# Column sums by narrow matmuls and a shorter lead of the low-rank products, in a graph layer kernel on Trainium2

## The chip, the cores and the metric

The kernel runs on one core of one Trainium2 chip. The metric is the device time of one execution in microseconds. A core has a matrix engine (TensorE, PE in the profile, with its weight loads as PEld), VectorE (DVE), ScalarE (ACT), GpSimd (POOL) and SyncE (SP), which here only issues transfers. Each engine works through its own list of instructions in order and waits on semaphores that others raise. Matmuls read a stationary operand (the weights, loaded ahead) and a moving one, and write PSUM, of which there are eight banks of 128 x 512 fp32.

## The reference

Two layers over 1250 nodes of 512 features, with 21250 weighted edges. The change lies in the first half of the second layer:

```
xn = layernorm(x)
x = x + relu(segment_sum(((xn @ U * s) @ Vt)[src] * w, dst) + bias)      # rank 64
      + mix(xn)

def mix(x):                       # 8 heads of 64
    q, k, v = split(x @ w_qkv)
    q = softmax(q, over the 64 of a head)
    k = softmax(elu(k) + 1, over all nodes)
    context = k^T v               # 64 x 64 for each head
    return (q @ context) @ w_proj + b_proj
```

Ahead of it stand the first layer (a graph convolution, linear attention, a small feed-forward net), behind it a wavelet feed-forward net and the output. All matrix products are made of three products of a high and a low part in fp32r (`THREE`), which gives them nearly fp32 precision.

## The kernel before

The nodes lie in T = 10 tiles of 128 (the last has 98 rows). The kernel has one hand-written list of instructions for each engine; the order in the code is the order of execution, and semaphores tie the engines together.

In the stage that the change touches the following is computed.

- For the mixing part: the softmax of k over the nodes has a maximum for each column, `kmax`, made tile by tile in `tile1` (L1339). TensorE transposes it (L1836), VectorE reduces it (L1359) and multiplies it into `et` (L1361), and TensorE spreads it over all partitions by products with the identity into the bank `pH` (L1841). ScalarE copies that to `kmaxb` (L668). For each tile t VectorE subtracts it (`z_sub`, L1378), ScalarE takes the exponential and its high part (`zexp`, L638 and L640), VectorE the low part (`z_lo`, L1382). Then `keys(t)` on TensorE makes, in the four banks of `zbank`, the sum over nodes of exp(k)^T xn: four groups of three 512-column matmuls (L1857). It also makes the column sums of exp(k): two matmuls of 512 columns with a matrix of ones as weights (L1852), which leave the same sums in all 128 partitions of `pKV[0]`. After the last tile VectorE picks the diagonal of each 128 x 128 block, reduces it to `ksum` (128 x 4), and takes its reciprocal (L1412 to L1415). ScalarE and VectorE scale the four banks by it (L692, L1419), TensorE transposes them (L1876), ScalarE and VectorE split them into `ZT` (L697, L1424), and TensorE multiplies by the weights of v (L1888) and, later, by those of the projection (L1928).
- For the graph part: the adjacency matrix `AT` is multiplied by the 64 columns of xn @ U. The work is cut in SUMS = 30 steps, k = 0 to 29, in three spans of 4, 4 and 2 destination tiles, ten source tiles each. In a step `turn_weights(k)` transposes up to four blocks of `AT` into the bank `pT` or `pA` by turns (L1818), ScalarE copies the high part into a ring of three buffers `ATr` (`a2_hi`, L648), VectorE the low part (`a2_lo`, L1367), and `low_rank(k)` multiplies it into one bank, `sbank` (L1827, L1828). At the end of a span the bank is drained into `agT` (`g2_hi`, L653; `g2_lo`, L1374), and the first `low_rank` of the next span waits for that.

On TensorE the two parts are woven together: ahead of the loop stand steps 0 to 3, in the loop each `keys(t)` is followed by two steps (`steps_at(t)` gives k = 4 + 2t and the next), behind it come the others, around the scaling and its products. `low_rank` lags `turn_weights` by two steps.

The reciprocal of `sumq` (L1394) belongs to the softmax of q and is used only after the loop (`softmax`, L1432). `ones2`, 128 x 2 ones in fp32r, is there already, for the degrees in the first layer (L1641); the 2-column matmuls L1762 to L1764 belong to the last step of the feed-forward net of the first layer, L1754 and L1755 to its other steps. L1553 and L1592 are matmuls of the first stage.

Of the kernel before, what the change touches and what calls it, by code (L numbers as in the profile page):

```python
# [28 lines left out]
P = 128  # L29
# [59 lines left out]
def build(nc, a, out):  # L89
    ctx = ExitStack()  # L90
    with ctx:
# [24 lines left out]
        def region(name, *groups):  # L116
# [3 lines left out]
            for group in groups:  # L120
                used = 0
                with ExitStack() as r:
                    for n, shape, *dt in group:
# [19 lines left out]
                     ("pairs", [P, P]), ("rows1", [2, 2, P], F32R), ("onesr", [P, P], F32R),  # L143
# [10 lines left out]
        onesr = RE["onesr"]  # L154
# [106 lines left out]
        for n in ("ld_edge", "ld_x", "ld_x2", "ld_w0", "ld_w1", "ld_w2", "ld_w3", "ld_wo",  # L261
                  "c_pool", "c_dve", "w_hi", "w_lo", "w_lo2", "ld_xb", "e_dve", "e_pe", "sd",
                  "at_zero", "consts", "pad_zero", 
                  "xn_ok", "xt_ps", "xt_hi", "xt_lo", "q_mm", "k_mm", "v_mm", "h_mm", "kv_mm",
                  "q_er", "q_elu", "k_er", "k_elu", "k_hi", "k_lo", "v_hi", "v_lo", "h_out",
                  "oh_dve", "rest_ok", "rest_ps", "flag_ok", "rs", "rest_oh", "rest_mm", "rest_acc", "oh_act", "oh_src", "oh_pool", "oh_y", "a_mm", "a_acc", "out_st",
                  "bd_ok", "degp_ok", "degp_pool", "at_done", "dhl_hi", "dhl_lo", "kvt_ps", "ksb_ps", "deg_ps", "deg_ok", "deg_sqrt", "dinv_ok",
                  "g_hi", "g_lo", "wo_hi", "wo_lo", "kvt_hi", "kvt_lo", "ksb_ok", "m_mm", "m_hi", "m_lo",
                  "ats_hi", "ats_lo", "agg_mm", "mix_mm", "qs_ok", "qt_ps", "qt_hi", "qt_lo", "x_ld0", "x_ld1", "b_ld",
                  "xb_ok", "x1_ok", "bias_ok",  # L270
                  "ln_var", "ln_sqrt", "ln_ok", "x128_ok", "y_ok", "fw_ld", "fp", "fn_ok", "pads_ok", "f20_ok",
                  "fw_ps", "fw_hi", "fw_lo", "ft_ps", "ft_ok", "f_mm", "f_hi", "f_lo", "f6_mm", "x2_ok",
                  "init2", "z_xlo", "ld_small",
                  "v1_hi", "v1_lo", "p1_lo", "kmax_z", "z_one", "kmax_ok", "sq", "c1", "zs_a", "zs_d", "kz", "kt_lo", "vt_lo", "b2_ok", "a2_ps", "a2_lo", "sx", "pt_lo", "b3_ok",
                  "f1_ps", "f1_hi", "f1_lo", "f2_ps", "f2_hi", "f2_lo", "w1_mm", "w1_hi", "w1_lo",
                  "s_add", "s_n", "s_hi", "s_lo", "ll_mm", "ll_hi", "ll_lo", "hh_mm", "hh_g", "hh_hi", "hh_lo", "o_mm", "o_ok"):
            s(n)
# [132 lines left out]
        def _(act):  # L410
# [258 lines left out]
            zexp(0, 0, True)  # L669
            zexp(1, 1, True)  # L670
            a2_hi(2)
# [18 lines left out]
            act.wait_ge(S["z_mm"], T + after["z_mm"])  # L690
# [58 lines left out]
        def _(pool):  # L749
# [130 lines left out]
            pool.memset(onesr[:].bitcast(F32), 1.0).then_inc(S["c1"], 1)  # L880
# [37 lines left out]
        def _(v):  # L918
# [436 lines left out]


# [32 lines left out]
            z_lo(0, 0)  # L1389
            z_lo(1, 1)  # L1390
            a2_lo(2)
            a2_lo(3)
            v.wait_ge(S["sq"], 2 * T)
            step(v.reciprocal(sumq[:], sumq[:]))  # L1394
            for t in range(T):
# [7 lines left out]
                if t + 2 < T:  # L1403
# [5 lines left out]
            v.wait_ge(S["z_one"], T)  # L1409
            v.wait_ge(S["z_klo"], T + after["z_klo"])  # L1410
            diag = et[:].rearrange("p (c n) -> p c n", c=KC)
            step(v.tensor_tensor(diag, pKV[0][:, :].rearrange("p (c n) -> p c n", c=KC),  # L1412
                                 ident[:].rearrange("p (c n) -> p c n", c=1).broadcast_to([P, KC, P]), ALU.mult))
            step(v.tensor_reduce(ksum[:], diag, AX, ALU.add))
            v.reciprocal(ksum[:], ksum[:]).then_inc(S["zr_ok"], 1)  # L1415
            v.wait_ge(S["zr_ok"], 1 + after["zr_ok"])
            v.wait_ge(S["z_mm"], T + after["z_mm"])
# [26 lines left out]
            v.wait_ge(S["c1"], 6)  # L1444
# [80 lines left out]
        def _(pe):  # L1525
# [312 lines left out]
            pe.wait_ge(S["nu_lo"], T + after["nu_lo"])  # L1838
            pe.wait_ge(S["cm_ok"], 1 + after["cm_ok"])
# [3 lines left out]
            turn_weights(2)  # L1843
            low_rank(0)
            turn_weights(3)
            low_rank(1)

            def keys(t, u, first=False, rows=P):
                pe.wait_ge(S["z_xlo"], t + 1)
                pe.wait_ge(S["z_klo"], t + 1 + after["z_klo"])  # L1850
                for x in range(2):
                    ins = pe.matmul(pKV[0][:, :], onesr[0:rows, :], khl2[0:rows, u, x, :], start=(first and x == 0), stop=(rows < P and x == 1),  # L1852
                                    skip_group_check=True)
                ins.then_inc(S["z_one"], 1)
                for b, bank in enumerate(zbank):
                    for n, (x, y) in enumerate(THREE):
                        ins = pe.matmul(bank[:, :], khl2[0:rows, u, x, b * P:(b + 1) * P], xT[0:rows, u, y].rearrange("p c n -> p (c n)"),  # L1857
                                        start=(first and n == 0), stop=(rows < P and n == 2), skip_group_check=True)
                ins.then_inc(S["z_mm"], 1)

            pe.wait_ge(S["c1"], 6)
            for t in range(T):
                keys(t, t % 2, t == 0, LAST if t == T - 1 else P)
                for k in steps_at(t):
                    turn_weights(k)
                    low_rank(k - 2)

            turn_weights(24)
            low_rank(22)
            turn_weights(25)  # L1870
            low_rank(23)
# [5 lines left out]
            ins.then_inc(S["zt_ps"], 1)  # L1877
            turn_weights(26)
            low_rank(24)
            turn_weights(27)  # L1880
            low_rank(25)
# [8 lines left out]
            ins.then_inc(S["kt_mm"], 1)  # L1890
            turn_weights(28)
            low_rank(26)
            turn_weights(29)
            low_rank(27)
# [126 lines left out]
```

## Time and profile before

| | |
|---|---|
| Time, median of 3 runs | 725.4 us (723.25 to 726.44) |
| The profiled execution: its time, and its span from first to last instruction | 726.44 us, 724.0 us |
| TensorE matmul busy | 599.8 us, 83% |
| VectorE busy | 486.9 us, 67% |
| ScalarE busy | 313.1 us, 43% |
| GpSimd busy | 241.2 us, 33% |
| Chain that ended last | PE 73%, DVE 17%, ACT 3%, DMA 2%, issue 2% |
| Mean granted TensorE clock | 0.908 of 2.4 GHz |

A row of a timeline gives the start, the busy time, the engine, the line of the kernel, the operation, what is written and read, and how many instructions; in brackets stands how long the engine was idle before it and who released it. Busy times of successive matmuls overlap, so their pace is read from one start to the next. The chain of waits gives only the time that each piece holds on the way to the last instruction.

### The profile page before, as it was taken

The page shows a single profiled execution, that of the slowest core. Times are in us where ns is not written, and L with a number is a line of the kernel's source. Part 1 is how long each engine was busy: PE and PEld are TensorE (multiplying, and loading weights), DVE is VectorE, ACT ScalarE, POOL GpSimd, SP SyncE. Part 2 cuts the span into 40 slices and gives each one's busy share as a digit, 9 for nine tenths or more (in the row PEclk, how much of TensorE's full clock was granted, in tenths as well). Part 3 has the DMA queues.
Part 4 walks back from the last instruction along what each step waited for, and adds up shares of the span by engine and source line. Part 5 has one row for each costly group of instructions (what it writes and reads, how often), then busy time and mean ns, then how long its engine had stood idle before and what let it go on. Part 6 is the DMA issues. An engine that isn't in the chain of part 4 may idle for free.

```text
span 724.0 us, 9428 instructions
## 1 busy us (share of the span) xinstructions
PE 599.8 (83%) x3008; PEld 489.2 (68%) x3008; DVE 486.9 (67%) x997; ACT 313.1 (43%) x583; POOL 241.2 (33%) x220
## 2 busy tenths in 40 slices
PE   0588898989995349999973999399998998999598
PEld 0366786868884337788852778378886886666496
DVE  3768576858788876766657897535557555666644
ACT  1646466666763332111112555234445775310361
POOL 7425454545456531544657500300001221010050
PEclk9989799999998569999995899579999999999869
DMA  8200000000001100103113000000002000200003
GB/s 314 74 0 1 2 1 0 0 0 0 0 1 59 27 32 14 30 22 74 26 59 123 2 0 1 0 1 0 0 1 73 0 1 1 63 11 1 0 1 141
DMA packets 15019, 20.98 MB, mean 29 GB/s; under 512 B 3244, under 2 KB 5984, under 8 KB 14986
## 3 DMA queue, kind: packets, MB, share of 16 engines
q1 hardware_dynamic: 13274, 17.16, 7.4%
q10 hardware_dynamic: 1712, 3.41, 1.3%
q8 instruction: 18, 0.29, 0.2%
q14 instruction: 15, 0.12, 0.1%
HBM read 18.00 MB, written 2.56 MB: 28 GB/s over the span
## 4 chain that ended last, share of the span: by engine, by line
PE 73%; DVE 17%; ACT 3%; DMA 2%; issue 2%; DVEq 2%; POOL 0%; POOLq 0%; ACTq 0%
PE pK L1661 5%; PE pA L1553 5%; PE pV L1661 5%; PE pQ L1779 4%; PE pK L1779 4%; PE pQ L1592 4%; PE pK L1592 3%; PE pV L1592 3%; PE pH L1592 2%; PE pH L1919 2%; PE pQ L1919 2%; DVE degp L1134 2%; PE pV L1779 2%; PE pH L1671 2%; PE pQ L1671 2%
## 5 line engine op out<-in xcount | busy, mean ns | idle before, releaser
L772 POOL TENSOR_TENSOR Loh<-onehot,whl 128x512 fp32r<-128x512 f32 x85 | 89.6, 1055 | 98.6 <-DVE onehot L1009 98.6
L1009 DVE TENSOR_SCALAR onehot<-iota_src,srclo 128x128 f32<-128x128 f32 x170 | 59.0, 386 | 20.6 <-issue 14.7
L1553 PEld LDWEIGHTS pA<-Roh,Loh 128*128 128x128 f32 x340 | 51.8, 198 | 27.0 <-DVE Roh L1011 16.7
L1553 PE MATMUL pA<-Roh,Loh 128*128 128x200 f32 x340 | 54.0, 282 | 13.8 <-DVE AT L1037 9.1
L896 POOL TENSOR_TENSOR xT<-xn,xT 128x512 fp32r<-128x512 f32 x10 | 13.0, 1297 | 121.9 <-ACT xT L632 121.8
L451 ACT ACTIVATE away<-iota_key,key 128x200 f32<-128x200 f32 x85 | 38.6, 454 | 24.8 <-PE pA L1553 24.6
L1661 PE MATMUL pK<-G,ATs 128*128 128x512 f32 x150 | 38.6, 419 | 12.0 <-DVE G L1187 12.0
L1037 DVE TENSOR_TENSOR AT<-AT,pA 128x200 f32 x85 | 30.6, 360 | 25.6 <-PE pA L1553 24.6
L794 POOL TENSOR_TENSOR ATs<-AT,ATs 128x1280 fp32r<-128x1280 f32 x10 | 29.8, 2987 | 50.0 <-ACT ATs L512 50.0
L1661 PEld LDWEIGHTS pK<-G,ATs 128*128 128x128 f32 x150 | 30.7, 206 | 18.7 <-issue 12.0
L453 ACT ACTIVATE Roh<-away,onesf 128x200 fp32r<-128x200 f32 x85 | 39.3, 463 | 2.8
L1592 PE MATMUL pQ<-wsl,xT 128*128 128x512 f32 x120 | 37.4, 447 | 0.3 <-DVE flagint L1021 0.2
L539 ACT ACTIVATE xT<-pT 128x512 fp32r<-128x512 f32 x10 | 6.0, 598 | 70.2 <-PE pT L1650 70.2
L1661 PE MATMUL pV<-G,ATs 128*128 128x512 f32 x150 | 34.9, 390 | 0.0
L1779 PE MATMUL pQ<-Wq,xT 128*128 128x512 f32 x120 | 32.4, 423 | 1.5 <-DVE xT L1320 1.5
L1592 PE MATMUL pH<-wsl,xT 128*128 128x512 f32 x120 | 33.3, 406 | 0.0
L1592 PE MATMUL pK<-wsl,xT 128*128 128x512 f32 x120 | 32.2, 396 | 0.0
L1661 PEld LDWEIGHTS pV<-G,ATs 128*128 128x128 f32 x150 | 28.1, 188 | 5.8
L1592 PE MATMUL pV<-wsl,xT 128*128 128x512 f32 x120 | 32.0, 395 | 0.0
L1779 PE MATMUL pK<-Wk,xT 128*128 128x512 f32 x120 | 29.9, 398 | 0.0
L1533 PE MATMUL pT<-ident,xn 128*128 128x128 f32 x40 | 6.5, 287 | 26.7 <-ACT xn L431 26.7
L1779 PEld LDWEIGHTS pQ<-Wq,xT 128*128 128x128 f32 x120 | 23.4, 202 | 6.6 <-DVE xT L1320 1.9
(572 smaller groups left out, 1549.5 us busy)
## 6 DMA issues: line engine op xcount, KB each, us to landing
xb<-in_x SPq DMA_DIRECT2D x9, 256.0 KB, 2.6
out<-nodes SPq DMA_DIRECT2D x9, 256.0 KB
wraw<-in_L_mix_w_qkv SPq DMA_DIRECT2D x2, 1024.0 KB, 12.1
qbuf<-in_L_mix_w_qkv SPq DMA_DIRECT2D x2, 1024.0 KB, 6.3
nodes<-in_x ACTq DMA_DIRECT2D x1, 1280.0 KB, 6.6
nodes<-in_x ACTq DMA_DIRECT2D x1, 1024.0 KB, 9.7
wraw<-in_L_mix_w_qkv ACTq DMA_DIRECT2D x1, 1024.0 KB, 14.0
wraw<-in_L_gnn_W SPq DMA_DIRECT2D x1, 1024.0 KB, 13.9
```

What stands on the lines that cost most here:

```text
L451: act.activation(away[:, j % 3, :], iota_key[:], ACT.Abs, bias=key[:, ds(2 * g, 1)], scale=-1.0).then_inc(S["oh_y"], 1)
L453: act.activation(Roh[:, j % 3, 0, :], away[:, j % 3, :], ACT.Relu, bias=onesf[:, 0:1], scale=-1.0).then_inc(S["oh_act"], 1)
L772: pool.tensor_tensor(Loh[:, r], o, w, ALU.mult).then_inc(S["oh_pool"], 1)
L794: pool.tensor_tensor(ATs[:, u, 1], AT[:, :, ds(t * P, P)], ATs[:, u, 0].bitcast(F32), ALU.subtract).then_inc(S["ats_lo"], 1)
L1009: ins = v.tensor_scalar(onehot_[:, r, c, :], iota_src[:], srclo[:, ds(col + c, 1)], None, ALU.is_equal)
L1037: v.tensor_tensor(win, win, pA[:, 0:T * WIN].rearrange("p (s w) -> p s w", s=T), ALU.add)\
L1553: ins = pe.matmul(pA[:, 0:T * WIN], Loh[:, r, c, part, :], Roh[:, r, c, :], start=(c + part == 0), stop=(c + part == 2))
L1592: ins = pe.matmul(bank[:, :], xT[:, u, x, c, :], wsl[:, k, y, c, :], start=(c == 0 and n == 0), stop=(c == KC - 1 and n == 2))
L1661: ins = pe.matmul(pG[u][:, :], ATs[:, u, x, s_, :], G[:, y, s_, :], start=(s_ + n == 0), stop=(s_ == T - 1 and n == 2))
L1671: ins = pe.matmul(pM[u][:, :], xT[:, u, x, c, :], WO[:, y, c, :], start=(c + n == 0), stop=(c == KC - 1 and n == 2))
L1779: ins = pe.matmul(o, xT[:, u, x, c, :], w[:, y, c, :], start=(c + n == 0), stop=(c == KC - 1 and n == 2))
L1919: pe.matmul(pM[u][:, :], xT[:, u, x, c, :], MW[:, y, c, :], start=(c + n == 0), stop=False)
```

## The change

The column sums are made by 2-column matmuls: for each of the four blocks of 128 key columns the high and the low part of exp(k) are loaded as weights and multiplied by `ones2`, which leaves the sums of a block in 128 partitions and one column pair of `pKV[0]`. VectorE then copies four columns instead of picking a diagonal; the semaphore `z_one` and the matrix `onesr` go. `low_rank` lags `turn_weights` by one step instead of two, throughout. Ahead of the loop `low_rank(0)` and `turn_weights(2)` are issued before the products that spread the maximum, and `low_rank(2)` comes ahead of the loop. On ScalarE and VectorE the split of step 2 comes before the second exponential and its low part. The reciprocal of `sumq` moves from behind the split of step 3 to ahead of the reduction of the maximum.

```diff
@@ scalar
             zexp(0, 0, True)
+            a2_hi(2)
             zexp(1, 1, True)
-            a2_hi(2)
             a2_hi(3)
...
             act.wait_ge(S["zr_ok"], 1 + after["zr_ok"])
-            act.wait_ge(S["z_mm"], T + after["z_mm"])
@@ gpsimd
-            pool.memset(onesr[:].bitcast(F32), 1.0).then_inc(S["c1"], 1)
@@ vector
             tile1(T - 1, 1, last=True)
 
+            v.wait_ge(S["sq"], 2 * T)
+            step(v.reciprocal(sumq[:], sumq[:]))
             v.wait_ge(S["cm_ps"], 1 + after["cm_ps"])
...
             z_lo(0, 0)
+            a2_lo(2)
             z_lo(1, 1)
-            a2_lo(2)
             a2_lo(3)
-            v.wait_ge(S["sq"], 2 * T)
-            step(v.reciprocal(sumq[:], sumq[:]))
...
-            v.wait_ge(S["z_one"], T)
-            v.wait_ge(S["z_klo"], T + after["z_klo"])
-            diag = et[:].rearrange("p (c n) -> p c n", c=KC)
-            step(v.tensor_tensor(diag, pKV[0][:, :].rearrange("p (c n) -> p c n", c=KC),
-                                 ident[:].rearrange("p (c n) -> p c n", c=1).broadcast_to([P, KC, P]), ALU.mult))
-            step(v.tensor_reduce(ksum[:], diag, AX, ALU.add))
+            v.wait_ge(S["z_mm"], T + after["z_mm"])
+            step(v.tensor_copy(ksum[:], pKV[0][:, 0:2 * PAIRS].rearrange("p (c n) -> p c n", n=2)[:, :, 0]))
             v.reciprocal(ksum[:], ksum[:]).then_inc(S["zr_ok"], 1)
             v.wait_ge(S["zr_ok"], 1 + after["zr_ok"])
-            v.wait_ge(S["z_mm"], T + after["z_mm"])
@@ tensor
             pe.wait_ge(S["nu_lo"], T + after["nu_lo"])
+            low_rank(0)
+            turn_weights(2)
             pe.wait_ge(S["cm_ok"], 1 + after["cm_ok"])
             for p in range(PAIRS):
                 ins = pe.matmul(pH[:, p * P:(p + 1) * P], et[:, p * P:(p + 1) * P], ident[:], start=True, stop=True)
             ins.then_inc(S["cmb_ps"], 1)
-            turn_weights(2)
-            low_rank(0)
+            low_rank(1)
             turn_weights(3)
-            low_rank(1)
+            low_rank(2)
 
             def keys(t, u, first=False, rows=P):
                 pe.wait_ge(S["z_xlo"], t + 1)
                 pe.wait_ge(S["z_klo"], t + 1 + after["z_klo"])
-                for x in range(2):
-                    ins = pe.matmul(pKV[0][:, :], onesr[0:rows, :], khl2[0:rows, u, x, :], start=(first and x == 0), stop=(rows < P and x == 1),
-                                    skip_group_check=True)
-                ins.then_inc(S["z_one"], 1)
                 for b, bank in enumerate(zbank):
                     for n, (x, y) in enumerate(THREE):
                         ins = pe.matmul(bank[:, :], khl2[0:rows, u, x, b * P:(b + 1) * P], xT[0:rows, u, y].rearrange("p c n -> p (c n)"),
                                         start=(first and n == 0), stop=(rows < P and n == 2), skip_group_check=True)
+                    for x in range(2):
+                        ins = pe.matmul(pKV[0][:, 2 * b:2 * b + 2], khl2[0:rows, u, x, b * P:(b + 1) * P], ones2[0:rows, :],
+                                        start=(first and b + x == 0), stop=(rows < P and x == 1), skip_group_check=True)
                 ins.then_inc(S["z_mm"], 1)
...
             for t in range(T):
                 keys(t, t % 2, t == 0, LAST if t == T - 1 else P)
                 for k in steps_at(t):
                     turn_weights(k)
-                    low_rank(k - 2)
+                    low_rank(k - 1)
 
             turn_weights(24)
-            low_rank(22)
+            low_rank(23)
             turn_weights(25)
-            low_rank(23)
             pe.wait_ge(S["zs_a"], 2)
             pe.wait_ge(S["zs_d"], 2)
...
             ins.then_inc(S["zt_ps"], 1)
+            low_rank(24)
             turn_weights(26)
-            low_rank(24)
+            low_rank(25)
             turn_weights(27)
-            low_rank(25)
...
             ins.then_inc(S["kt_mm"], 1)
+            low_rank(26)
             turn_weights(28)
-            low_rank(26)
+            low_rank(27)
             turn_weights(29)
-            low_rank(27)
             low_rank(28)
             low_rank(29)
```

## Rows read from the trace of the kernel before

**Rows 1.** The chain of waits in the key loop (start us, us on the chain, what).

```profile
562.89 0.46 PE pKV L1852 x2
...
567.89 0.46 PE pKV L1852 x2
...
605.07 0.68 PE pQ L1857 x3
```

**Rows 2.** Stretch: length, busy us of PE, PEld, DVE, ACT, POOL, granted clock, DMA.

```profile
562.70:567.70 5.00, 5.00 (x27) 4.05 (x26) 2.68 (x5) 3.69 (x7) 1.30 (x1) 1.00 0.00 0
```

**Rows 3.** TensorE's timeline, 2-column matmuls ending the feed-forward net (start us, busy us).

```profile
448.48 0.17 PE L1762 MATMUL pKV<-w,H 128*128 128x2 f32 x1
448.51 0.25 PE L1763 MATMUL pKV<-w,H 128*128 128x2 f32 x1
...
451.42 0.25 PE L1762 MATMUL pKV<-w,H 128*128 128x2 f32 x1
```

**Rows 4.** The same table of stretches, over those matmuls.

```profile
449.00:451.00 2.00, 2.00 (x20) 2.00 (x20) 1.52 (x3) 0.76 (x2) 0.00 (x0) 1.00 0.00 0
455.00:458.30 3.30, 3.30 (x16) 3.30 (x16) 0.00 (x0) 0.00 (x0) 0.00 (x0) 0.50 0.00 0
```

**Rows 5.** Timeline of all engines around steps 10 and 11, in tile 3.

```profile
575.95 0.60 PE L1818 MATMUL pT<-ident,AT 128*128 128x128 f32 x4
...
576.85 0.60 PE L1818 MATMUL pA<-ident,AT 128*128 128x128 f32 x4
...
577.20 0.47 PE L1827 MATMUL pKV<-ATr,uhl 128*128 128x512 f32 x1
577.22 0.69 DVE L1367 TENSOR_TENSOR ATr<-pT,ATr 128x512 fp32r<-128x512 f32 x1 [0.26 <-ACT ATr L648]
...
578.72 0.74 DVE L1374 SCALAR_TENSOR_TENSOR agT<-pKV,s,agT 128x512 fp32r<-128x512 f32 x1
```

**Rows 6.** Timeline of all engines around steps 20 and 21, in tile 8.

```profile
601.81 0.48 PE L1827 MATMUL pKV<-ATr,uhl 128*128 128x512 f32 x1
...
603.28 0.75 DVE L1374 SCALAR_TENSOR_TENSOR agT<-pKV,s,agT 128x512 fp32r<-128x512 f32 x1 [0.35 <-ACT agT L653]
```

**Rows 7.** TensorE's and VectorE's timelines between the last tile and the loop.

```profile
552.95 1.13 PE L1841 MATMUL pH<-ident,et 128*128 128x128 f32 x8 [2.79 <-DVE et L1361]
...
550.20 0.69 DVE L1359 TENSOR_REDUCE ksum<-pQ 128x4 f32<-128x512 f32 x1
...
552.73 0.68 DVE L1367 TENSOR_TENSOR ATr<-pT,ATr 128x512 fp32r<-128x512 f32 x1
...
559.80 0.64 DVE L1394 RECIPROCAL sumq<-sumq 128x80 f32<-128x80 f32 x1
```

**Rows 8.** Chain of waits at the loop's start, and the stretch ahead.

```profile
557.64 0.70 PE pKV L1852 x2
...
554.00:557.70 3.70, 3.48 (x14) 2.28 (x12) 1.99 (x4) 2.76 (x5) 0.00 (x0) 0.54 0.00 0
```

**Rows 9.** Chain of waits, TensorE's timeline and a stretch, behind the loop.

```profile
607.91 0.61 DVE et L1412
...
609.26 0.19 DVE ksum L1415
...
611.03 0.41 PE L1876 MATMUL pK<-ident,xn 128*128 128x128 f32 x2 [3.00 <-DVE rt L1419]
...
612.00:615.50 3.50, 3.50 (x19) 3.39 (x18) 1.11 (x2) 1.74 (x4) 0.00 (x0) 0.51 0.03 7
```

**Rows 10.** TensorE's timeline in the first stage, at two gaps, and the stretches behind.

```profile
75.71 0.74 PE L1553 MATMUL pA<-Roh,Loh 128*128 128x200 f32 x4 [1.50 <-DVE AT L1037]
...
124.89 0.67 PE L1553 MATMUL pA<-Roh,Loh 128*128 128x200 f32 x4 [2.34 <-DVE AT L1037]
...
76.50:77.00 0.50, 0.50 (x2) 0.40 (x2) 0.50 (x3) 0.00 (x0) 0.25 (x1) 0.50 0.00 0
...
124.90:128.00 3.10, 3.10 (x18) 2.73 (x19) 3.06 (x9) 1.39 (x3) 2.18 (x3) 1.00 0.00 0
```

More of the change, by code:

```diff
@@ L142, in build @@
                     [("N0", [P, 2, 2, 20]), ("hin", [P, FFL, REM + 1], F32R), ("st3", [P, T, 3, 6]),
-                     ("pairs", [P, P]), ("rows1", [2, 2, P], F32R), ("onesr", [P, P], F32R),
+                     ("pairs", [P, P]), ("rows1", [2, 2, P], F32R),
                      ("wt16", [P, 4, 16]), ("iota16", [P, 16]), ("pairm", [P, P], F32R),
@@ L153, in build @@
         w3h, w3l, mask2, res, nmr2 = (RE[n] for n in ("w3h", "w3l", "mask2", "res", "nmr2"))
-        onesr = RE["onesr"]
         N0, hin, st3, pairs, rows1 = (RE[n] for n in ("N0", "hin", "st3", "pairs", "rows1"))
@@ L273, in build @@
                   "init2", "z_xlo", "ld_small",
-                  "v1_hi", "v1_lo", "p1_lo", "kmax_z", "z_one", "kmax_ok", "sq", "c1", "zs_a", "zs_d", "kz", "kt_lo", "vt_lo", "b2_ok", "a2_ps", "a2_lo", "sx", "pt_lo", "b3_ok",
+                  "v1_hi", "v1_lo", "p1_lo", "kmax_z", "kmax_ok", "sq", "c1", "zs_a", "zs_d", "kz", "kt_lo", "vt_lo", "b2_ok", "a2_ps", "a2_lo", "sx", "pt_lo", "b3_ok",
                   "f1_ps", "f1_hi", "f1_lo", "f2_ps", "f2_hi", "f2_lo", "w1_mm", "w1_hi", "w1_lo",
@@ L1443, in _ @@
             v.wait_ge(S["ld_b2"], 32 + after["ld_b2"])
-            v.wait_ge(S["c1"], 6)
+            v.wait_ge(S["c1"], 5)
             step(v.tensor_copy(b2[0:2, :, :], xn[0:2, :, :]))
@@ L1858, in keys @@
                                         start=(first and n == 0), stop=(rows < P and n == 2), skip_group_check=True)
+                    for x in range(2):
+                        ins = pe.matmul(pKV[0][:, 2 * b:2 * b + 2], khl2[0:rows, u, x, b * P:(b + 1) * P], ones2[0:rows, :],
+                                        start=(first and b + x == 0), stop=(rows < P and x == 1), skip_group_check=True)
                 ins.then_inc(S["z_mm"], 1)
-            pe.wait_ge(S["c1"], 6)
+            pe.wait_ge(S["c1"], 5)
             for t in range(T):
```

## The prediction

> Throughout, T(k) is turn_weights(k) (four TensorE transposes, L1818), hi(k) and lo(k) are its split by ScalarE (L648) and VectorE (L1367), and L(k) is low_rank(k) (L1827 and L1828). "Start to start" is the pace at which TensorE takes instructions; the busy times of single matmuls overlap and are longer.
>
> **What bounds the kernel now.** I read the chain of waits first (TensorE holds 73% of it), then the stretch that the diff touches, from the last tile of the q/k/u products (548 us) to the products with Wp (625 us).
>
> The key loop, ten tiles from 557.6 to 605.8 [rows 1, 8], is bound by TensorE alone: it is busy 5.00 of 5.00 us, at the full clock, and one tile follows the other every 5.00 us [rows 1, 2]. Of these, the two column-sum matmuls (L1852) hold 0.46 us of the chain [rows 1]. Nothing in the loop waits for ScalarE or VectorE, because between the issue of T(k) and that of L(k) lie the keys of one tile.
>
> On both sides TensorE waits. Before the loop it idles 2.79 us until VectorE has written the column maximum into et [rows 7], then fills the time of the kmaxb, exp and split chain with T(2), L(0), T(3), L(1). After the loop it idles 3.00 us for VectorE's column sum, reciprocal and scaling [rows 9].
>
> **Part 1, the column sums.** Per tile two 512-column matmuls (0.46 us) go, and eight of 2 columns come, each with a 128-column weight load of its own. The nearest rows are the 2-column matmuls of L1762 to L1764, same types and shape: from 448.51 to 451.42 there are 27, so 26 steps, 2.91/26 = 0.112 us each at the full clock [rows 3, 4]. At half of it, from 455.0 to 458.3, some 16 of them fill 3.30 us: 0.21 us each [rows 4]. In the new order they stand in pairs between groups of three wide matmuls. A wide one hides the load of the narrow one behind it, but the load of the next narrow or wide one then stands open behind a narrow one, so each narrow one adds one load. I take 8 x 0.112 = 0.89 us, less 0.46: +0.43 us per tile, **+4.3 us** for ten. Lower end: the two narrow ones of a pair cost one load, not two: 4 x 0.14 = 0.56, +1 us in all. Upper end: at half the clock, 1.68 - 0.46 = 1.2 us, +12 us.
>
> The Trainium skill (TensorE: Matmul & The Clock Gate, Back-to-back issue gap) puts the isolated gap of a matmul of 1 to 64 columns at an issue floor of about 25 ns. By that alone this term would be 8 x 0.025 - 0.46 = -0.26 us per tile, so -2.6 us and the sum 6.9 us lower; the row of 0.112 us, where a fresh weight load stands before each, speaks against it.
>
> **Part 2, L one step earlier.** In tile t, with k = 4 + 2t, TensorE now runs keys, T(k), L(k-1), T(k+1), L(k). The last was L(k-1) before. L(k) waits for lo(k), which needs hi(k), which needs T(k), only just issued. Behind it in TensorE's queue stand the whole keys of the next tile, so the wait isn't covered.
> The size, in tile 3 (k = 10): T(10) starts at 575.95; lo(10) runs 577.22 to 577.91 [rows 5]. The slot behind T(11) comes at 577.20 [rows 5]. With 0.04 us for the semaphore (an estimate) L(10) starts at 577.95: +0.75 us. The two paths don't depend on the column sums, so it holds in each plain tile: tiles 0, 1, 2, 4, 5, 6, 7, 7 x 0.75 = **+5.3 us**. Lower end 0.5 each, if TensorE's slot comes a little later; upper 0.9.
> In tiles 3 and 8, L(k) opens a new span and must also wait for g2_lo, the drain of the sum bank, which ScalarE starts (L653) behind hi(k+1) and VectorE ends (L1374). In tile 3 it ends at 578.72 + 0.74 = 579.46, so L(10) starts 2.3 us after its slot of 577.20 [rows 5]. In tile 8 it ends at 603.28 + 0.75 = 604.03, against a slot at 601.81: +2.25 us [rows 6]. Together **+4.5 us**. Before, L(10) and L(20) came a tile later, when the drain was long over. L(2) leaves the loop for the stretch ahead and the shorter L(20) enters: **-0.2 us**.
> In tile 9 the wait of L(22) lies beside VectorE's work and costs nothing.
>
> **Part 3, ahead of the loop.** The reciprocal of sumq, 0.64 us [rows 7], now stands ahead of the maximum of pQ on VectorE, which started at 550.20 right behind the last tile's work [rows 7]; so et and lo(0), queued behind it, come 0.66 us later. Its old place, 559.80, was behind the first z_lo and off the path.
> On TensorE, L(0) and T(2) now stand ahead of the pH matmuls, whose output is kmaxb. L(0) needs lo(0), and VectorE does that behind et: 552.73 + 0.68 + 0.66 = 554.07 [rows 7]. The pH matmuls are so held behind a wait for work that is later than their own input. L(0) starts at 554.11. The clock had fallen from 2.4 to 1.2 GHz at 554.0, behind a gap of 2.79 us [rows 7, 8]; here the gap is 3.9 us, and I take half. A T and an L take 576.85 - 575.95 = 0.90 us at the full clock [rows 5], so 1.8 at half. The eight pH passes each load 128 columns, 8 x 0.21 = 1.7 us, and some 0.2 us pass till the last has drained: 557.8, against 552.95 + 1.13 = 554.1 before. That is +3.7 us; at the full clock T and L would take 0.9 us less and the passes 0.8 less, so +2.0.
> The chain kmaxb, z_sub, exp, hi, z_lo then takes as long as before: from 554.1 to 557.5, when keys(0) started at 557.64 [rows 8]. But now L(2) stands ahead of keys(0), and lo(2) is behind z_lo(0) on VectorE: 0.6 us (after its hi, which runs under z_lo) and 0.5 us for L(2) itself, +1.1 us. Sum: **+4.8 us**. Swapping hi(2) and exp(1), lo(2) and z_lo(1) costs nothing: keys(1) is 5 us away.
> TensorE also idles, between T(3) and L(2), for some 2.5 to 3 us, since L(1) and T(3) fill only about 1 us of the chain. The gaps of 2.79 and of 3.00 us were each followed by some 3.5 us at half the clock, 554.0 to 557.7 and 612.0 to 615.5 [rows 7 to 9]. If that comes again at the loop's start, it costs half of it, 1.8 us; I take **+1.3 us** between 0 and 1.8.
>
> **Part 4, behind the loop.** The product with ident and the reduction go, 607.91 to 609.26, 1.35 us. In comes a copy of 128x4 out of PSUM; the nearest row is the reciprocal of 128x4, 0.19 us [rows 9], and I take 0.25 with its semaphore. The z_mm wait is no new one: the loop's last product ended at 605.75 [rows 1]. VectorE sets this stretch, so **-1.1 us** (-0.9 to -1.2). The idle gap of TensorE shrinks from 3.0 to about 1.7 us (L(23) moves in too). The half-clock stretch at 612.0 to 615.5, 0.51 [rows 9], may go; only the eight or so transposes in it were on the path, at 0.1 us extra each. **-0.5 us** between 0 and -1. In the tail L(26) now stands ahead of T(28), on which the last L(28) hangs: two loads, **+0.2 us**. Dropping the memset of onesr is POOL's and far off the path.
>
> **Sum.** 4.3 + 5.3 + 4.5 - 0.2 + 4.8 + 1.3 - 1.1 - 0.5 + 0.2 = +18.6 us. The profiled execution took 726.44 us with a span of 724.0, so 745 us for one like it. It was the slowest of three; against the median of 725.4 it gives **744 us**.
>
> **Rivals.**
> *The loop loses its clock.* The waits and the narrow matmuls thin out TensorE's work. A run of narrow ones alone was enough: at 449 to 451 us the clock was 1.00, at 455 to 458 0.50, with TensorE busy throughout [rows 4]. A gap of 1.50 us at 75.7 was followed by half the clock too [rows 10]. Against it: behind a gap of 2.34 us at 124.9 it stayed whole (124.9 to 128.0, 1.00) [rows 10], and here 2-column ones are only 0.9 us of a 6.2 us tile, in pairs. Price: 5.4 us of work per tile doubles, and hides the wait of 0.75: about +4.7 us per tile, so +47 over all ten, 790 us; in two or three tiles +10, 755 us. Some stretch of it around tiles 3 or 8, at +1.8 each, is inside my range.
> *Milder waits.* If lo(k) comes in time for L(k), or the wait falls on work that slips under it, part 2 shrinks to the two span changes. With the full clock at the start: 18.6 - 5.3 - 1.7 - 1.3 = +10, 736 us. For it: several small terms are from one tile. Against it: the slot and lo(10) are read in the same tile, 0.75 us apart.
> *Not slower.* TensorE would have to pass waits and loads: a queue that runs ahead of a waiting L(k), with the loads pulled ahead. The price of a narrow one would then be the 0.03 us seen once, between the first two at 448.48 and 448.51 [rows 3], 10 x (0.24 - 0.46) = -2.2 us, and parts 2 and 3 fall to the reciprocal's 0.66: -2.2 + 0.7 - 1.1 - 0.2 = -2.8, 722.6 us. It decides from 0.46/8 = 0.058 us per narrow one, and only with waits that don't block. Against it: 26 steps in a row at 0.112 [rows 3], and none of the rows read shows TensorE starting a matmul ahead of one that waits.
>
> **How the numbers follow.** Forecast 0.80, clock rival 0.10, milder waits 0.07, not slower 0.03. The range goes from 737.5 (lower ends of part 1 and the start's clock) to 753 (two or three extra half-clock stretches). What this kernel's measurement tells from no change is about 0.5%, 3.6 us; the not-slower case would split between same and faster.
>
> **What would show it.** Right: ten tiles of about 6.2 us, in each an idle of about 0.75 us before L1827 released by VectorE's L1367; in tiles 3 and 8 one of 2.3 us released by L1374; 80 matmuls of 128x2 at 0.11 us pace; pH matmuls at about 556, keys(0) at 562.3. Part 1 is wrong if the narrow ones pace below 0.06 us; part 2 if L1827 has no idle before it in the loop; part 3 if keys(0) starts before 560; the forecast if the granted clock in the loop is under 0.9 or the loop ends less than 10 us later than before.

## The result and the profile after

The changed kernel takes 747.55 us (median; 746.93 to 748.93), the kernel before beside it 724.94 us: a ratio of 1.032 (95% interval 1.029 to 1.034), 22.6 us slower. The forecast was 744, with a range of 737.5 to 753. The direction and the places of the loss are as forecast. The size is 4 us short, and one of its terms was missed by far more than that: the clock.

The waits of TensorE in the stage, from its table of waits (line waited, released by: total us, times, longest):

```profile
PE pKV L1819 <- DVE ATr L1366: 10.9, 10, 3.7
PE pKV L1819 <- DVE agT L1373: 4.1, 2, 2.2
PE pK L1867 <- DVE rt L1411: 1.2, 1, 1.2
```

Before, no low_rank in the loop waited; now one waits in each of tiles 0 to 8 (L1819 is the old L1827, L1366 the old L1367, L1373 the old L1374). The long ones are the two new gaps ahead of the loop, 3.72 and 3.17 us, and two for the drain of the sum bank.

TensorE's timeline, ahead of the loop and in tile 1 (it answers to rows 5, 7 and 8 of before):

```profile
555.32 0.77 PE L1819 MATMUL pKV<-ATr,uhl 128*128 128x512 f32 x1 [3.72 <-DVE ATr L1366]
...
557.15 1.81 PE L1835 MATMUL pH<-ident,et 128*128 128x128 f32 x8
...
563.03 0.79 PE L1819 MATMUL pKV<-ATr,uhl 128*128 128x512 f32 x1 [3.17 <-DVE ATr L1366]
...
572.54 0.85 PE L1846 MATMUL pK<-xT,khl 128*128 128x512 f32 x3
573.24 0.28 PE L1849 MATMUL pKV<-ones,khl 128*128 128x2 f32 x2
573.37 0.94 PE L1846 MATMUL pV<-xT,khl 128*128 128x512 f32 x3
574.15 0.28 PE L1849 MATMUL pKV<-ones,khl 128*128 128x2 f32 x2
574.29 0.94 PE L1846 MATMUL pH<-xT,khl 128*128 128x512 f32 x3
...
578.20 0.50 PE L1819 MATMUL pKV<-ATr,uhl 128*128 128x512 f32 x1 [0.51 <-DVE ATr L1366]
578.53 0.39 PE L1820 MATMUL pKV<-ATr,uhl 128*64 128x512 f32 x1
578.76 0.86 PE L1846 MATMUL pK<-xT,khl 128*128 128x512 f32 x3
```

Read the starts. From the keys at 572.54 to those at 578.76 the tile takes 6.22 us, against 5.00 [rows 1, 2]. Three wide and two narrow matmuls take 574.29 - 573.37 = 0.92 us, three wide ones alone took 0.69: a pair costs 0.23. The idle time in brackets, 0.51, is less than what the wait costs in pace, since the modelled ends of the matmuls ahead reach into it.

The table of stretches (length, busy PE, PEld, DVE, ACT, POOL, granted clock, DMA) in tiles 0, 1, 4 and 9:

```profile
565.00:568.00 3.00, 3.00 (x11) 2.52 (x10) 0.24 (x1) 0.00 (x0) 0.00 (x0) 0.50 0.00 0
574.00:577.00 3.00, 3.00 (x20) 2.60 (x19) 1.30 (x2) 0.81 (x2) 0.84 (x1) 1.00 0.00 0
593.00:596.00 3.00, 3.00 (x10) 2.42 (x10) 1.30 (x2) 0.84 (x2) 1.05 (x1) 0.50 0.03 5
628.00:631.00 3.00, 3.00 (x10) 2.52 (x10) 0.00 (x0) 0.00 (x0) 0.00 (x0) 0.50 0.00 0
```

TensorE is busy all the time in all four, but 20 matmuls fall into the 3 us at 2.4 GHz and 10 or 11 into those at 1.2. Slices of 0.5 us show half the clock at 562 to 569, from within the gap ahead of the loop on, at 592.5 to 596.5, behind the wait in tile 3, and at 627 to 641, behind the wait in tile 8. The last stretch lasts 14 us although TensorE works in nearly all of it.

A balance of the profiled executions, in us. The stage runs from the first transpose of step 0 (547.97 before, 549.40 after) to the first product with Wp (624.82, 652.13). The keys of a tile are marked by their first product into pK.

| Stretch | Before | After | Difference |
|---|---|---|---|
| Up to the stage | 547.97 | 549.40 | +1.4 |
| To the first keys | 10.21 | 14.65 | +4.4 |
| Tile 0 | 5.01 | 8.49 | +3.5 |
| Five plain tiles (1, 2, 5, 6, 7) | 25.0 | 31.1 | +6.1 |
| Tiles 3 and 8 (long waits) | 9.6 | 14.8 | +5.2 |
| Tile 4 | 5.0 | 7.8 | +2.8 |
| Last keys to the transposes of the scaled sums | 8.20 | 10.92 | +2.7 |
| Those to the product with Wp | 13.79 | 15.00 | +1.2 |
| The stage in all | 76.85 | 102.73 | +25.9 |
| Behind it, to the end of the span | 99.2 | 95.1 | -4.1 |

The code ahead of and behind the stage is the same but for one memset on GpSimd. Behind it the clock was half at 683.5 to 694 and 697 to 704.5 before, and at 712 to 720 only after. In the other profiles below this last part took 95.1 to 100.1 us, and in two of one and the same kernel (n2_lag and n2_again) 95.6 and 98.9. So a profiled execution can be off by some 5 us for reasons outside the change, and the experiments are read by the length of the stage first, and by the medians second.

### The profile page after: what moved, and what is told of

It is laid out like the page before. It is cut to its first block, busy times and chain, and to the rows that moved or that the text cites. A ratio compares the mean times of both kernels' runs of the same rounds, so it can differ in the third digit from the quotient of the medians.

```text
span 747.2 us, 9544 instructions
## 1 busy us (share of the span) xinstructions
PE 612.1 (82%) x3068; PEld 499.3 (67%) x3068; DVE 484.2 (65%) x996; ACT 312.7 (42%) x583; POOL 240.1 (32%) x219
## 4 chain that ended last, share of the span: by engine, by line
PE 72%; DVE 18%; ACT 4%; issue 2%; DMA 2%; DVEq 2%; POOL 0%; POOLq 0%; ACTq 0%
PE pA L1545 5%; PE pK L1653 5%; PE pV L1653 5%; PE pQ L1771 4%; PE pK L1771 4%; PE pK L1584 3%; PE pV L1584 3%; PE pQ L1584 3%; PE pH L1584 2%; PE pH L1910 2%; PE pQ L1910 2%; DVE degp L1131 2%; PE pV L1771 2%; DMA wraw<-in_L_mix_w_qkv 1%; PE pQ L1663 1%
## 5 line engine op out<-in xcount | busy, mean ns | idle before, releaser
L1366 DVE TENSOR_TENSOR ATr<-pT,ATr 128x512 fp32r<-128x512 f32 (+1 forms) x15 | 9.0, 600 | 33.2 <-ACT ATr L647 33.2
```

## The experiments

Each kernel was timed in turns with the kernel before, on one chip; unless another ratio is given, "stage" is the stretch defined above, 76.85 us before and 102.73 after.

### The parts one by one

**n1_sums**: the kernel before, with the narrow column sums and the copy alone.

```diff
-                for x in range(2):
-                    ins = pe.matmul(pKV[0][:, :], onesr[0:rows, :], khl2[0:rows, u, x, :], ...)
...
+                    for x in range(2):
+                        ins = pe.matmul(pKV[0][:, 2 * b:2 * b + 2], khl2[0:rows, u, x, b * P:(b + 1) * P], ones2[0:rows, :], ...)
```

> The kernel before with part 1 and the 4-column copy alone: narrow column sums, all else in its old order. Theory (each narrow matmul costs one open weight load, 0.115 us; the loop keeps its clock): 10 x 0.44 - 1.1 = +3.3 us, a tile of 5.44 us, and no idle of TensorE in the loop. Rival (the narrow matmuls thin out TensorE's work so that the clock falls in the loop): half the clock in some tiles even without any wait, +8 us or more.

Measured: 728.6 us against 723.3, ratio 1.0065 (1.0043 to 1.0087). Tiles of 5.44 us, full clock in the loop, no low_rank waiting in it; the stage took 79.34 us, +2.5. The stretch of the loop from the table of stretches:

```profile
562.00:602.00 40.00, 40.00 (x236) 33.72 (x235) 20.70 (x31) 28.09 (x46) 9.02 (x7) 1.00 0.00 1
```

TensorE is busy for all of 40 us, at 1.00. The term of +0.43 per tile holds, and by themselves the narrow matmuls don't take the clock.

**n2_lag**: the kernel before, with the lag of one step alone.

```diff
+                if t == 0:
+                    low_rank(2)
                 for k in steps_at(t):
                     turn_weights(k)
-                    low_rank(k - 2)
+                    low_rank(k - 1)
```

> The kernel before with part 2 alone: low_rank lags by one step in the loop and behind it, the sums stay two 512-column matmuls; the stretch ahead of the loop stays, with low_rank(2) behind keys(0). Theory (waits, and the two long ones cost clock too): 7 x 0.75 + 2.3 + 2.3 + 0.4 = +10.3 us of waits and orders, and another 2 to 5 us where the clock falls to half behind the waits of tiles 3 and 8: +12 to +15. Rival (the clock fell in the changed kernel only because of the narrow matmuls): full clock behind both waits, +10.

Measured: 735.6 us (733.1 to 742.1), ratio 1.020 (1.014 to 1.025), wide because the four executions differ by their clock (mean granted clock 0.914 in the fastest, 0.901 in the slowest). The profile is of the fastest: stage 87.84, +11.0. A plain tile takes 5.78 us, 0.77 more than before; tile 3 takes 7.41, +2.4; tile 8 takes 6.54 against 4.60, +1.9. So the waits alone give 7 x 0.77 + 2.4 + 1.9 = +9.7. In this profile the rival was right: the clock stayed whole behind both long waits.

**n2_again**: the same kernel once more.

> The same kernel as n2_lag (lag of one step alone, 512-column sums), whose profiled execution was the fastest of four (733 to 742 us) and kept the full clock behind both long waits. Theory (whether the clock falls behind such a wait changes from run to run): a slower execution here, 736 to 742, with half the clock behind at least one of the waits, and the same waits of 0.51, 2.16 and 1.93 us. Rival (wide sums always keep the clock there): full clock again, 733 to 735.

Measured: one execution of 735.0 us, stage 87.54, the same waits, and again the full clock behind both. The stretches behind the two long waits in n2_again:

```profile
581.40:585.40 4.00, 4.00 (x20) 3.26 (x21) 1.31 (x2) 1.49 (x3) 1.30 (x1) 1.00 0.00 0
611.20:615.20 4.00, 4.00 (x21) 3.37 (x22) 0.00 (x0) 0.09 (x1) 0.28 (x1) 1.00 0.00 0
```

Both at 1.00, with 20 or 21 matmuls in 4 us. My theory missed here. The slowest execution of n2_lag, 742.1 us, has no profile, so these two don't say what its clock did behind the waits.

**n3_start**: the kernel before, with the new order ahead of the loop alone.

```diff
+            low_rank(0)
+            turn_weights(2)
             pe.wait_ge(S["cm_ok"], 1 + after["cm_ok"])
...
-            turn_weights(2)
-            low_rank(0)
+            low_rank(1)
             turn_weights(3)
-            low_rank(1)
+            low_rank(2)
...
-                    low_rank(k - 2)
+                    if k > 4:
+                        low_rank(k - 2)
```

The moves of the split of step 2 and of the reciprocal are in it too, as in the change itself.

> The kernel before with part 3 alone: order ahead of the loop (low_rank 0 and turn_weights 2 ahead of the pH matmuls, low_rank 2 ahead of keys(0), reciprocal moved, split order), the loop with its old lag and sums. Theory: keys(0) 4.8 to 5.0 us later, and half the clock over most of tile 0, +2.2: +7 us. Rival (the gap of 3.2 us ahead of the loop costs no clock without narrow matmuls): +4.8.

Measured: 733.0 us, ratio 1.0134 (1.011 to 1.016), +9.7; stage 84.02, +7.2. The keys come 5.2 us later, and tile 0 takes 6.41 us instead of 5.01. Two waits on TensorE's timeline, and the stretch behind the second:

```profile
553.35 0.76 PE L1827 MATMUL pKV<-ATr,uhl 128*128 128x512 f32 x1 [3.72 <-DVE ATr L1369]
...
560.99 0.79 PE L1827 MATMUL pKV<-ATr,uhl 128*128 128x512 f32 x1 [3.15 <-DVE ATr L1369]
...
561.00:567.00 6.00, 6.00 (x14) 4.61 (x15) 1.89 (x3) 0.76 (x2) 0.00 (x0) 0.51 0.01 3
```

The clock, 0.51 for 6 us behind the gap of 3.15, fell without any narrow matmul. The theory held in the stage; the median is 2.5 us higher still, which the stage doesn't explain.

The three stages add up to 2.5 + 11.0 + 7.2 = +20.7, but in the profile of the whole it is +25.9, five microseconds more.

### Where the parts meet

**a6_wide**: the changed kernel with part 1 undone.

```diff
+                for x in range(2):
+                    ins = pe.matmul(pKV[0][:, :], onesr[0:rows, :], khl2[0:rows, u, x, :], ...)
...
-                    for x in range(2):
-                        ins = pe.matmul(pKV[0][:, 2 * b:2 * b + 2], khl2[0:rows, u, x, b * P:(b + 1) * P], ones2[0:rows, :], ...)
```

> The changed kernel with part 1 undone (two 512-column sum matmuls and the diagonal again), parts 2 and 3 kept. Theory by orders alone: -4.4 in the loop, +1.1 behind it, 744 us, a plain tile of 5.78 us, and the clock still half behind the waits of tiles 3 and 8. Rival (the open weight loads of the narrow matmuls are what lets the clock fall behind these waits): full clock in tiles 4 and 9, another -6, 738.

Measured: 741.2 us, ratio 1.0235 (1.020 to 1.027); stage 93.96, +17.1. The wait in tile 3 and the stretches behind both long waits:

```profile
586.62 0.47 PE L1827 MATMUL pKV<-ATr,uhl 128*128 128x512 f32 x1 [2.16 <-DVE agT L1376]
...
586.70:590.70 4.00, 4.00 (x21) 3.26 (x21) 1.30 (x2) 1.49 (x3) 1.29 (x1) 1.00 0.00 0
616.50:620.50 4.00, 4.00 (x21) 3.35 (x22) 0.00 (x0) 0.07 (x1) 0.27 (x1) 1.00 0.00 0
```

The same wait of 2.16 us, and a clock of 1.00 behind it. The narrow sums cost 2.5 us of stage alone (n1_sums), but 102.73 - 93.96 = 8.8 us on top of the waits. The forecast of the rival, the full clock, held in the profile; whether its reason did is taken up further down. By the medians the difference is 6.4 us, between the theory's 3.3 and the rival's 9.3.

**a5_cols**: the changed kernel with 128 moving columns instead of 2.

```diff
-                        ins = pe.matmul(pKV[0][:, 2 * b:2 * b + 2], khl2[0:rows, u, x, b * P:(b + 1) * P], ones2[0:rows, :], ...)
+                        ins = pe.matmul(pKV[0][:, b * P:(b + 1) * P], khl2[0:rows, u, x, b * P:(b + 1) * P], onesr[0:rows, :], ...)
```

> The changed kernel with 128 instead of 2 moving columns in each of the 80 column-sum matmuls. Theory (their price is the weight load, 0.115 us each): the tiles stay at 6.2 us and the time at 747.5 within 2 us. Rival 1 (price by columns): a tile would be longer by 8 x 0.05 us. Rival 2 (2-column matmuls are what let the clock fall behind the waits of tiles 3 and 8, since with 512-column sums it stayed whole): full clock there, -6 us, 741.

Measured: 748.0 us, ratio 1.0337 (1.030 to 1.037); plain tiles of 6.22 to 6.23 us, stage 102.67. 64 times the columns cost nothing, so the price of these matmuls isn't that of their columns. It fits one open weight load for each; no run varies the load itself, so a fixed price of the same size for each matmul isn't excluded. The stretches behind the two long waits:

```profile
590.50:594.50 4.00, 4.00 (x13) 3.25 (x14) 1.30 (x2) 1.43 (x3) 1.29 (x1) 0.57 0.01 4
624.50:628.50 4.00, 4.00 (x14) 3.25 (x14) 0.00 (x0) 0.00 (x0) 0.00 (x0) 0.56 0.00 0
```

0.57 and 0.56: the clock fell behind both, so in this profile more columns at the same pace didn't hold it.

**a1_span**: the changed kernel, but the first low_rank of a span keeps its old place.

```diff
                 for k in steps_at(t):
                     turn_weights(k)
+                    if k - 1 in (T, 2 * T):
+                        continue
+                    if k - 2 in (T, 2 * T):
+                        low_rank(k - 2)
                     low_rank(k - 1)
```

> The changed kernel, but low_rank(10) and low_rank(20), the first of a span, keep their old lag of two steps, so they no longer wait for the drain of the sum bank. Theory (two waits of 2.16 and 1.93 us and the half clock behind each): the waits shrink to nothing, -3.6 us with the plain wait of the step that now stands there, and the clock stays whole in tiles 4 and 9 and behind the loop, another -6: 738 us. Rival (the clock falls there whatever the waits, by the narrow matmuls): -3.6 alone, 744.

Measured: 745.5 us, ratio 1.0288 (1.027 to 1.031), 2 us less than the changed kernel, where the theory had 9.6. The stage shrank by 6.9 us to 95.85. Tiles 3 and 4 took 4.90 + 6.57 instead of 7.83 + 7.80, and tile 8 with the stretch behind the loop 4.46 + 8.15 instead of 6.95 + 10.92: together 9.4 less, at the full clock (593 to 597 us at 1.00). But later the clock fell in the products with the weights of v, on TensorE's timeline and in the table of stretches:

```profile
630.02 9.57 PE L1883 MATMUL pKV<-ZT,Wv 128*128 128x128 f32 x48 [0.50 <-DVE ZT L1416]
...
633.00:643.00 10.00, 9.86 (x43) 8.79 (x44) 1.45 (x3) 1.41 (x4) 0.00 (x0) 0.50 0.01 2
```

These 48 took 6.36 us in the changed kernel and 9.57 here. So in the profiles the waits and the clock behind them are worth what the theory said, and a fall elsewhere gave back 2.6 us of it; the part behind the stage took 100.1 us here and 95.1 in the changed kernel's profile, and that is where the rest went.

### The stretch ahead of the loop

**a3_l2**: the changed kernel, with the pH matmuls first again and low_rank(2) behind keys(0).

```diff
-            low_rank(0)
-            turn_weights(2)
             pe.wait_ge(S["cm_ok"], 1 + after["cm_ok"])
...
             ins.then_inc(S["cmb_ps"], 1)
+            low_rank(0)
+            turn_weights(2)
             low_rank(1)
             turn_weights(3)
-            low_rank(2)
...
+                if t == 0:
+                    low_rank(2)
```

> The changed kernel with the pH matmuls again ahead of low_rank(0) and turn_weights(2), and low_rank(2) behind keys(0); the reciprocal and the split order stay moved. Theory: keys(0) comes 4.3 us earlier (only the reciprocal's 0.66 us stays of part 3), and with no gap of 3.2 us ahead of it tile 0 runs at the full clock, -2.2: 741 us. Rival (the chain of kmaxb, exp and splits sets keys(0) whatever TensorE does before): less than 2 us.

Measured: 743.2 us (738.5 to 746.5), ratio 1.024 (1.020 to 1.028). From the first transpose to the keys 10.23 us instead of 14.65, -4.4; tile 0 took 6.80 us instead of 8.49. The two orders undone here, a waiting low_rank ahead of the pH matmuls and low_rank(2) ahead of the keys, were the loss; the theory held in the stage (97.04, -5.7) and within 2.2 us in the median.

**a4_fill**: the changed kernel with needless transposes in the second gap.

```diff
             turn_weights(3)
+            pe.wait_ge(S["nk_er"], 2 * T + after["nk_er"])
+            for r in range(24):
+                pe.transpose(pK[:, (r % 4) * P:(r % 4 + 1) * P], ident[:], ident[:])
             low_rank(2)
```

> The changed kernel with 24 needless transposes into the free bank pK between turn_weights(3) and low_rank(2), about 2.7 us of work in the idle stretch of 3.17 us. Theory (the idle gap is what takes the clock in tile 0): no order and no wait changes, but low_rank(2) and tile 0 run at 2.4 GHz, -2.6 us: 745. Rival (the low clock there is left over from the one that began at 555, or narrow work doesn't hold it): 747 to 748.

Measured: 749.4 us (742.2 to 752.7), ratio 1.0315 (1.025 to 1.038): no gain in the time. In the place it was made for it did what the theory said. The filler and the wait that is left, and the stretch behind:

```profile
558.10 2.78 PE L1841 MATMUL pK<-ident 128*128 128x128 f32 x24
561.45 0.49 PE L1819 MATMUL pKV<-ATr,uhl 128*128 128x512 f32 x1 [0.56 <-DVE ATr L1366]
...
561.50:567.50 6.00, 5.65 (x32) 4.57 (x32) 2.48 (x4) 1.63 (x4) 0.00 (x0) 1.00 0.00 0
...
640.00:644.00 4.00, 4.00 (x21) 4.00 (x20) 0.00 (x0) 0.00 (x0) 0.00 (x0) 0.50 0.01 4
```

The clock is 1.00, tile 0 takes 6.21 us instead of 8.49, and low_rank(2) leads to the keys 0.4 us sooner: 2.7 us. Later it lost them again, with half the clock behind both long waits and at 639 to 653 us. The gap was the cause of the slow tile 0; the clock saved there wasn't saved for the whole.

### A version that beats both

**b1_acc**: the kernel before, with VectorE adding up the exponentials.

```diff
-                for x in range(2):
-                    ins = pe.matmul(pKV[0][:, :], onesr[0:rows, :], khl2[0:rows, u, x, :], ...)
...
+            def z_add(t, u):
...
+                    v.tensor_tensor(qx[0:r, 0, :], qx[0:r, 0, :], (et, rt)[u][0:r, :], ALU.add).then_inc(S["z_one"], 1)
...
+            pe.wait_ge(S["z_one"], T)
+            for b in range(PAIRS):
+                ins = pe.matmul(pKV[0][:, 2 * b:2 * b + 2], qx[:, 0, b * P:(b + 1) * P], onesf[:, 0:2], start=True, stop=True)
```

`z_add(t, u)` is called behind `z_lo(t, u)`, and TensorE's lines stand behind `low_rank(21)`.

> The kernel before without any column-sum matmul in the loop: VectorE adds the exponentials of the ten tiles in fp32, and behind low_rank(21) four fp32 matmuls of 2 columns give the sums; the low part of Vt is made behind the scaling. Theory (the loop is bound by TensorE, VectorE has 2.3 us free per tile): a tile of 4.55 us, -4.6 us over the loop, and the scaling starts 1.7 us earlier: -6 us, 719. Rival (the added 0.7 us per tile on VectorE comes between the splits and makes TensorE wait): tile of 5 us or more, no gain.

Measured: 719.3 us against 723.3, ratio 0.9936 (0.9905 to 0.9966). Tiles of 4.55 us, no low_rank waiting in the loop; stage 73.55, -3.3. By an estimate it would be -6, had the clock not fallen at 610.5 to 625 us (the stretch from the transposes of the scaled sums to the product with Wp took 16.48 us instead of 13.79). The fastest of its seven executions took 714.1 us, at a mean clock of 0.920.

**b2_spread**: the same, with the maximum spread by one instruction.

```diff
-            for p in range(PAIRS):
-                ins = v.tensor_scalar(et[:, p * P:(p + 1) * P], onesf[:], ksum[:, p:p + 1], None, ALU.mult)
-            ins.then_inc(S["cm_ok"], 1)
+            v.tensor_tensor(et[:].rearrange("p (c n) -> p c n", c=KC), onesf[:].rearrange("p (c n) -> p c n", c=1).broadcast_to([P, KC, P]),
+                            ksum[:].rearrange("p (c n) -> p c n", n=1).broadcast_to([P, KC, P]), ALU.mult).then_inc(S["cm_ok"], 1)
```

> The kernel of b1_acc, with the column maximum spread into et by one VectorE instruction of 128x512 instead of four of 128x128 (1.89 us in the kernel before). Theory: the idle stretch of TensorE ahead of the pH matmuls shrinks from 2.79 to 1.6 us, keys(0) comes 1.2 us earlier: 718 us, or 716 where the clock also stays whole there. Rival (another chain, TensorE's steps 0 to 3, then sets keys(0)): no gain over b1_acc, 719.

Measured: 718.5 us against 724.6, ratio 0.9918 (0.9892 to 0.9943), 6 us faster than before and 29 faster than the changed kernel. TensorE's timeline ahead of the loop, and the stretch behind it:

```profile
551.59 1.13 PE L1848 MATMUL pH<-ident,et 128*128 128x128 f32 x8 [1.64 <-DVE et L1361]
...
556.27 0.94 PE L1860 MATMUL pK<-xT,khl 128*128 128x512 f32 x3 [1.75 <-DVE khl L1382]
...
604.00:618.00 14.00, 12.57 (x90) 10.27 (x89) 7.32 (x15) 5.41 (x13) 0.00 (x0) 1.00 0.01 2
```

The gap ahead of the pH matmuls is 1.64 us instead of 2.79 [rows 7], the keys come at 8.51 us into the stage (9.84 in b1_acc), and the clock was whole in all of it: stage 68.80. That profile is of the fastest execution, 713.7 us; over the medians the step from b1_acc is within the two intervals and so not shown.

## Why the prediction came out as it did

**Part 1, the narrow sums: right.** Forecast +0.43 us per tile; n1_sums has 5.44 us against 5.00 to 5.01. The moving columns aren't the price, as a5_cols shows with 128 at the same pace; the fresh load is the one that fits. The Trainium skill (TensorE: Matmul & The Clock Gate, LDWEIGHTS) puts the load of P columns at about P/1.2 ns, by an estimate from it 107 ns for 128. At the full clock the traces are close to it, with 0.112 us [rows 3, 4] and 0.115 in n1_sums, but at half the clock a narrow matmul took 0.21 [rows 4]. The Trainium skill's issue floor of 25 ns (TensorE: Matmul & The Clock Gate, Back-to-back issue gap), by which the term would by an estimate have been -2.6 us, isn't reached here, where each matmul loads its weights.

**Part 2, the waits: right in kind and size.** Forecast 7 x 0.75 + 4.5; n2_lag has 7 x 0.77 + 4.3 (2.4 in tile 3, 1.9 in tile 8).

**Part 3, ahead of the loop: right, with its clock too small.** The keys were forecast 4.8 us later. Counted from the first instruction of keys(0) on both sides (L1852 stood ahead before) it is 14.65 - 9.67 = 5.0. The half clock at the loop's start was taken as +1.3 out of 0 to 1.8; it lasted 7 us and cost 8.49 - 6.22 = 2.3 in tile 0 (a4_fill), and 0.4 in low_rank(2).

**Part 4, behind the loop: right in its work.** From the end of Vt to the scaling VectorE took 1.57 us before (607.91 to 609.48) and takes 0.32 now, forecast -1.1. VectorE's timeline after:

```profile
634.57 0.68 DVE L1405 TENSOR_TENSOR Vt<-vraw,Vt 128x512 fp32r<-128x512 f32 x1
635.17 0.15 DVE L1407 COPY ksum<-pKV 128x4 f32<-128x4 f32 x1
635.36 0.18 DVE L1408 RECIPROCAL ksum<-ksum 128x4 f32<-128x4 f32 x1
635.57 0.75 DVE L1411 TENSOR_SCALAR et<-pH,ksum 128x512 f32<-128x512 f32 x1
```

The copy takes 0.15 us, begun under the end of Vt.

**The step that failed: the clock behind the long waits.** The forecast had the full clock behind the two waits of 2.3 us, because at 124.9 us it had stayed whole behind a gap of 2.34 [rows 10], and even a gain of 0.5 us behind the loop. It fell behind both:

```profile
592.35:592.85 0.50, 0.50 (x3) 0.36 (x4) 0.00 (x0) 0.50 (x2) 0.09 (x1) 1.00 0.00 0
592.85:596.25 3.40, 3.40 (x12) 2.83 (x11) 1.30 (x2) 0.99 (x2) 1.20 (x1) 0.50 0.02 5
626.50:626.98 0.48, 0.48 (x5) 0.40 (x3) 0.00 (x0) 0.00 (x0) 0.00 (x0) 1.00 0.00 0
627.00:640.60 13.60, 12.32 (x49) 10.65 (x48) 3.86 (x9) 2.58 (x6) 0.52 (x1) 0.50 0.00 0
```

In tile 4 that costs 7.80 - 6.21 = 1.6 us. Tile 3 ends where the clock falls and pays only its wait and its sums, 7.83 us against 7.41 + 0.44. The stretch from the last keys takes 10.92 us against 8.15 in a1_span, which has the same work there and one short low_rank more, at the full clock: 2.8. The next one takes 15.00 against 13.03 in n1_sums, less 0.2 for the order of its tail (the forecast's estimate): 1.8. Of this the kernel before had lost 0.8 itself. With tile 0 and low_rank(2) the clock costs 2.7 + 1.6 + 2.8 + 1.0 = 8.1 us in the stage, where the forecast had 1.3 - 0.5 = 0.8. The rest, 25.9 - 8.1 = 17.8, is what the forecast had for all its other terms. The granted clock over the loop (564.05 to 632.23) was 0.90, on the very mark under which the prediction called itself wrong. The clock rival named this way of losing, with a chance of 0.10 for the whole loop and with single stretches only as the upper part of the range. That the time was still close is in part luck: in the same profile the part behind the stage gave back 4 us, also by the clock.

What makes the clock fall behind these waits stays open. Four profiles have both the waits of 2.16 and 1.93 us and the matmuls of the sums that each load weights (after, a3_l2, a4_fill, a5_cols): half the clock behind all eight waits. Three have the waits and the 512-column sums (n2_lag, n2_again, a6_wide): full clock behind all six. The narrow matmuls alone don't take it (n1_sums), and a1_span, without the long waits, keeps the clock through the loop behind tile 0. That looks like a cause made of both, but a second difference runs along with it, and no run separates the two: where the waits lie in time.

In each of the thirteen profiles the granted clock changes only on one even beat: any two of its changes lie a whole number of equal steps apart. It keeps nearly in step with the program: from the first 2-column matmul of the feed-forward net (L1762 of the kernel before), ahead of the stage, to the fall of the clock behind it are 2.79 to 3.15 us in all thirteen. So where a wait lies on the beat follows from how long the work ahead of it takes, and that differs with the sums. In the four profiles with half the clock each long wait lies whole between two moments of the beat (but for 0.02 us once, in a4_fill), and the clock falls at the next moment, at most 1.1 us behind the end of the wait: 590.11 to 592.27 and then 592.85, 623.96 to 625.89 and then 626.99 in the changed kernel. In the three with the full clock a moment of the beat, reached by stepping along it from the nearest change, cuts each of the six waits in two: 580.88 lies within 580.18 to 582.34 in n2_lag, 580.01 within 579.16 to 581.32 in n2_again, 585.52 within 584.46 to 586.62 in a6_wide. The rows on which the forecast leaned fit as well: the gap of 2.34 us, 122.55 to 124.89, behind which the clock stayed whole, is cut at 123.94; the one of 1.50 us, 74.21 to 75.71, behind which it fell, isn't cut [rows 10]. Position alone isn't enough either. The longer gaps of 2.79 and 3.00 us in the kernel before are cut too, at 550.61 and 608.63, and the clock fell behind both [rows 7 to 9]; and a gap of 1.74 us in n1_sums, 611.63 to 613.37, lies whole between two moments and kept the clock. So a wait cut in two may have kept the clock whatever the sums were, and the eight against six don't show that the narrow sums matter. n2_lag with its waits moved along the beat by a microsecond of other work could tell, and wasn't run. How sure the full clock is in n2_lag is open as well: its four timed executions differ by 9 us at mean clocks of 0.901 to 0.916, and only the fastest was seen from inside.

By the same token the 5 us by which the whole costs more than its parts, and the 8.8 us of a6_wide, may come from where the waits lay in those profiles. Open too is why a stretch at half the clock lasts some 3.5 us in some places, 7 in others and 14 in others still (after at 627, a1_span at 632.5, a4_fill at 639, b1_acc at 610.5).

## What to carry to other kernels

An engine that runs its list in order pays for each wait with everything behind it: put a product that needs a round trip over two other engines at least one block of other work behind its input, and never ahead of work that is ready sooner. Replacing one wide matmul by several narrow ones pays only if the wide one costs more than one weight load for each of them; where a second engine has room in the loop, a running sum there takes the work off the bound engine altogether. Look at the granted clock behind every new gap of about 2 us or more, and ask whether the gap would be followed by the same clock if it came a microsecond sooner or later; cost it at either level, and judge small changes by the length of their stage as well as by the whole time.

## What was not expected of the hardware

- Half the clock with TensorE busy: at 628 to 631 us it was busy for 3.00 of 3.00 us with matmuls of 512 and of 2 columns and stayed at 0.50, until 641.
- 80 matmuls with 128 moving columns took as long as 80 with 2 (plain tiles of 6.22 to 6.23 us against 6.21 to 6.23).
- The same wait of 2.16 us was followed by half the clock in four profiles and by the full clock in three. The granted clock changed on an even beat, and the wait was whole between two of its moments in the four (but for 0.02 us in one) and cut by one in the three.
